# Feed-forward of two slices spread over all phases of the host slice, and weight pieces loaded two ahead

**Trace summary.** How to read it: one execution, slowest core, us unless ns; L and a number is a source line. 1 busy time by engine, 2 the same in 40 slices (tenths; PEclk the granted TensorE clock), 3 DMA queues, 4 the chain that set the end, 5 groups by cost and what they waited for, 6 DMA issues and landing times.

```text
span 2464.0 us, 53906 instructions; the slowest of 8 cores (2425.3 to 2464.0 us)
## 1 busy us (share of the span) xinstructions
PE 2178.7 (88%) x19104; PEld 639.3 (26%) x19104; DVE 1396.9 (57%) x1903; ACT 2113.5 (86%) x2257; POOL 228.1 (9%) x266
## 2 busy tenths in 40 slices
PE   4677888888779999999889999999899999997597
PEld 0122222222222222222222222222222222222242
DVE  6746777777666765233286664232577663323772
ACT  3478989899889998999989998999989989998461
POOL 3400111110100000000000000000000000000200
PEclk9889999999999999999999999999999999999687
DMA  9845555554623332333323222332333322311133
GB/s 288 290 150 182 173 160 168 171 163 151 219 74 108 113 108 86 121 121 121 133 91 112 91 73 77 120 121 102 129 104 110 111 95 106 128 60 61 52 114 109
DMA packets 62129, 311.81 MB, mean 127 GB/s; under 512 B 8112, under 2 KB 12208, under 8 KB 47536
## 3 DMA queue, kind: packets, MB, share of 16 engines
q1 hardware_dynamic: 53424, 281.10, 35.0%
q0 software_dynamic: 8448, 27.27, 2.8%
HBM read 249.61 MB, written 58.72 MB: 125 GB/s over the span
## 4 chain that ended last, share of the span: by engine, by line
ACT 34%; PE 30%; DVE 15%; DMA 10%; issue 8%; SPq 1%; ACTq 1%; DVEq 0%; POOL 0%; POOLq 0%
ACT e L564 33%; PE aux L715 12%; PE sc L640 7%; DMA wl<-w_piece 7%; PE nd L674 6%; PE sm L683 3%; DVE den L373 2%; DMA xb<-x_tok 1%; DVE tc L306 1%; PE meanps L620 1%; DVE tb L306 1%; DVE ta L300 1%; DVE den L370 1%; DMA w2q<-wo 1%; DVE st L319 1%
## 5 line engine op out<-in xcount | busy, mean ns | idle before, releaser
L564 ACT ACTIVATE e<-sc 128x1024 bf16<-128x1024 f32 x2048 | 1980.9, 1022 | 152.0 <-PE sc L640 122.6
L640 PE MATMUL sc<-kb 64*128 64x512 bf16 x4096 | 810.8, 391 | 89.1 <-ACT e L564 73.1
L674 PE MATMUL nd<-e,vb 128*32 128x512 bf16 x6400 | 499.0, 389 | 7.1 <-DVE num L357 6.1
L640 PEld LDWEIGHTS sc<-kb 64*128 64x128 bf16 x4096 | 206.7, 93 | 889.6 <-issue 888.4
L683 PE MATMUL sm<-e,ones 128*32 128x512 bf16 x4096 | 406.7, 386 | 0.0
L715 PE MATMUL aux<-xq,w1t 128*128 128x512 bf16 x1024 | 301.7, 405 | 61.8 <-DVE ta L412 26.1
L715 PE MATMUL aux<-hq,w2t 128*128 128x512 bf16 x1024 | 291.1, 397 | 0.0
L430 DVE TENSOR_SCALAR ta<-aux,b2q 128x512 f32<-128x512 f32 x24 | 18.0, 749 | 315.1 <-PE aux L715 315.1
L357 DVE COPY num<-nd 128x512 f32<-128x512 f32 x32 | 22.1, 691 | 243.1 <-PE sm L683 243.1
L674 PEld LDWEIGHTS nd<-e,vb 128*32 128x32 bf16 x6400 | 97.2, 94 | 191.4 <-issue 191.4
L674 PE MATMUL nd<-e,vall 128*32 128x512 bf16 x1792 | 144.0, 399 | 0.0
(11 more groups left out here) (87 smaller groups left out, 1373.5 us busy)
## 6 DMA issues: line engine op xcount, KB each, us to landing
vb<-Vd SPq DMA_DIRECT2D x25, 2048.0 KB, 13.3
kb<-Kd SPq DMA_DIRECT2D x24, 2048.0 KB, 10.2
xb<-x_tok SPq DMA_DIRECT2D x16, 2048.0 KB, 10.9
wl<-w_piece SPq DMA_DIRECT2D x64, 512.0 KB, 4.3
w1t<-w1q SPq DMA_DIRECT2D x128, 256.0 KB, 2.7
w2t<-w2q SPq DMA_DIRECT2D x32, 1024.0 KB, 5.0
Kd<-kb SPq DMA_DIRECT2D x8, 2048.0 KB, 7.5
Vd<-vall SPq DMA_DIRECT2D x7, 2048.0 KB, 16.2
```

What stands on the lines that cost most here:

```text
L564: a.activation(t["e"][k % NE], t["sc"][k % 2], AF.Exp, bias=t["shift"], scale=1.0).then_inc(S["exp"], 1)
L640: ins = te.matmul(t["sc"][k % 2][:, h * SW:(h + 1) * SW], kb[rows, kt * 128:(kt + 1) * 128], kb[rows, s * SW:(s + 1) * SW], start=True, st ...
L674: te.matmul(t["nd"][c:c + 32, :], vb[:, kt * 128 + c:kt * 128 + c + 32], e[:, h * SW:(h + 1) * SW], start=(kt == 0), stop=(kt == NKT - 1), ...
```

**Old kernel.**

| what | before |
|---|---|
| median of 3 runs | 2453.89 us (2449.49 to 2457.53) |
| profiled execution | 2465.53 us, slowest core's span 2464.0 us (2425.3 to 2464.0) |
| TensorE (PE) busy | 2178.7 us, 88% |
| ScalarE (ACT) busy | 2113.5 us, 86%; exps 1980.9 us in 2048 instructions |
| VectorE (DVE) busy | 1396.9 us, 57% |
| chain that ended last | ACT 34%, PE 30%, DVE 15%, DMA 10% (weight piece loads 7%) |

**Computes.**

```python
x = L0_attn_x                                   # [2, 8192, 1024] f32
def attn(x):                                    # 16 heads of 64
    xh = x.reshape(B, T, 16, 64)
    xc = xh - mean(xh, axis=1, keepdims=True)
    p = softmax(einsum('bthd,bThd->bhtT', xc, xc))
    return einsum('bhtT,bThd->bthd', p, xh).reshape(B, T, D)
def ffn(x):                                     # q(x, e, m): rounding to a small float format
    h = relu(q(q(x,4,3) @ q(w1,4,3).T + q(b1,4,3), 5, 10))
    y = q(q(h,4,3) @ q(w2,4,3).T + q(b2,4,3), 5, 10)
    return where(keep, y / 0.8, 0)
x = x + attn(layernorm(x))
x = x + ffn(layernorm(x))
```

**Patch.** The matmuls of the feed-forwards of slices 0 and 1 (in hosts 1 and 2, numbered from 0; the title's words count the hosts) are spread evenly: 480 of them over phases 26 to 261 and the last output unit's 32 over phases 265 to 282, which is phases 9 to 26 of the slice after the host. Slice 2's are spread over phases 26 to 252 in one run. The two aux PSUM buffers are taken in the order of a table, since the sums of a slice now come before the last output unit of the slice before. Weight pieces 0 and 1 are loaded before the first store of K, and each pair loads its pieces shifted by two.

```diff
-    for part, lo, hi in ((first, 26, 138), (second, 141, 252)):
-        for i, x in enumerate(part):
-            at[lo + i * (hi - lo) // len(part)].append(x)
+    at = [[] for _ in range(NPAIR * NPH)]
+    for fs in range(NS - 1):
+        work = [(fs, u, k) for u in range(NU) for k in range(last_k(u) + 1)]
+        lo = (fs + 1) * NP * NPH
+        if fs == NS - 2:
+            parts = ((work, 26, 252),)
+        else:
+            parts = ((work[:-32], 26, 261), (work[-32:], 265, 282))
+        for part, a, b in parts:
+            for i, x in enumerate(part):
+                at[lo + a + i * (b - a) // len(part)].append(x)
...
+def aux_order():
+    order = []
+    for fs in range(NS):
+        order += [("sum", fs, 0), ("sum", fs, 1)]
+        if 0 < fs < NS - 1:
+            order.append((fs - 1, NU - 1))
+        order += [(fs, u) for u in range(NU if fs >= NS - 2 else NU - 1)]
+    return {x: a for a, x in enumerate(order)}
...
     sp.wait_ge(S["s_v7"], 16 * NG)
+    for j in range(2):
+        load_wpiece(j)
     for s in range(NS):
...
             if s == 0:
-                for j in range(8):
-                    load_wpiece(p * 8 + j)
+                for j in range(p * 8 + 2, min(p * 8 + 10, 64)):
+                    load_wpiece(j)
                 continue
```

More of the change, by code:

```diff
@@ L62, with last_k, units_ending, ffn_units_after @@
 R11_K, R11_C = 2.0 ** 13, 1.25 * 2.0 ** -14
+def last_k(u):
+    return (D if u < NU1 else HF) // 128 - 1
 def ffn_schedule():
-    first = [(u, k) for u in range(NU1) for k in range(D // 128)]
-    second = [(NU1 + u, k) for u in range(NU2) for k in range(HF // 128)]
-    at = [[] for _ in range(NP * NPH)]
-    for part, lo, hi in ((first, 26, 138), (second, 141, 252)):
-        for i, x in enumerate(part):
-            at[lo + i * (hi - lo) // len(part)].append(x)
+    at = [[] for _ in range(NPAIR * NPH)]
[9 more added lines that the diff above has]
+                at[lo + a + i * (b - a) // len(part)].append(x)
     return at
 FFN_AT = ffn_schedule()
[L79 to L90, removed]
+def aux_order():
[6 more added lines that the diff above has]
+    return {x: a for a, x in enumerate(order)}
+AUX = aux_order()
+def units_ending(g):
+    return [(fs, u) for fs, u, k in FFN_AT[g] if k == last_k(u)]
+def ffn_units_after(g):
+    i = g % NPH
     if i in (0, 1):
         return []
-    phases = [ph - 1] if i > 2 else [ph - 3, ph - 2, ph - 1]
-    return [u for q in phases if q >= 0 for u in units_ending(q)]
+    return [x for q in ([g - 1] if i > 2 else [g - 3, g - 2, g - 1]) for x in units_ending(q)]
 W_PHASES = (5, 8, 11, 14, 19, 22, 25, 28)
@@ L203, in sync_program @@
             for i in range(NPH):
-                for u in units_ending(p * NPH + i):
+                for fs, u in units_ending(n * NPH + i):
                     if u + W1R < NU1:
-                        load_w1(s - 1, u + W1R)
+                        load_w1(fs, u + W1R)
                     if NU1 <= u < NU - W2R:
-                        load_w2(s - 1, u - NU1 + W2R)
-                        load_mask(s - 1, u - NU1 + W2R)
+                        load_w2(fs, u - NU1 + W2R)
+                        load_mask(fs, u - NU1 + W2R)
     fs = NS - 1
@@ L275, in gpsimd_program @@
                 for i in range(NPH):
-                    for u in ffn_unit_after(p, i):
+                    for fs, u in ffn_units_after(n * NPH + i):
                         if u >= NU1:
-                            store_y(s - 1, u - NU1)
+                            store_y(fs, u - NU1)
     attention_end(NPAIR - 1)
-    g.wait_ge(S["auxev"], (NS - 1) * (2 + NU) + 1)
+    g.wait_ge(S["auxev"], AUX["sum", NS - 1, 0] + 1)
     for ch in range(NP):
@@ L378, in ln2_stats @@
     def ln2_stats(s):
-        a = s * (2 + NU)
+        a = AUX["sum", s, 0]
         if s == 0:
@@ L385, in ln2_stats @@
         v.wait_ge(S["lnsum"], s + 1)
-        v.tensor_scalar(t["m2"], t["aux"][0], 1.0 / D, None, ALU.mult).then_inc(S["auxev"], 1)
+        v.tensor_scalar(t["m2"], t["aux"][a % 2], 1.0 / D, None, ALU.mult).then_inc(S["auxev"], 1)
         v.wait_ge(S["auxev"], a + 1)
         done(own(v.tensor_tensor(t["r2"], t["m2"], t["m2"], ALU.mult)))
-        v.scalar_tensor_tensor(t["r2"], t["aux"][1], 1.0 / D, t["r2"], ALU.mult, ALU.subtract
+        v.scalar_tensor_tensor(t["r2"], t["aux"][(a + 1) % 2], 1.0 / D, t["r2"], ALU.mult, ALU.subtract
                                ).then_inc(S["auxev"], 1)
@@ L406, in hidden @@
     def hidden(fs, u):
-        a = fs * (2 + NU) + 2 + u
+        a = AUX[fs, u]
         b = u % 2
@@ L422, in output @@
     def output(fs, u):
-        a = fs * (2 + NU) + 2 + NU1 + u
+        a = AUX[fs, NU1 + u]
         n = fs * NU2 + u
@@ L462, in vector_program @@
                 if s:
-                    for u in ffn_unit_after(p, i):
+                    for fs, u in ffn_units_after(n * NPH + i):
                         if u < NU1:
-                            hidden(s - 1, u)
+                            hidden(fs, u)
                         else:
-                            output(s - 1, u - NU1)
+                            output(fs, u - NU1)
     evacuate(NPAIR - 1)
@@ L549, in ln2_rstd @@
     def ln2_rstd(s):
-        a.wait_ge(S["auxev"], s * (2 + NU) + 2)
+        a.wait_ge(S["auxev"], AUX["sum", s, 0] + 2)
         a.activation(t["r2"], t["r2"], AF.Ln, bias=t["eps"], scale=1.0).then_inc(S["act"], 1)
@@ L568, in scalar_program @@
     fs = NS - 1
-    a0 = fs * (2 + NU) + 2
+    a0 = AUX[fs, 0]
     for ch in range(NP):
@@ L693, in ln2_sums @@
             te.wait_ge(S["auxev"], a)
-        te.matmul(t["aux"][0], t["onesf"], t["accs"], start=True, stop=True)
-        te.matmul(t["aux"][1], t["onesf"], t["accq"], start=True, stop=True).then_inc(S["lnsum"], 1)
+        te.matmul(t["aux"][a % 2], t["onesf"], t["accs"], start=True, stop=True)
+        te.matmul(t["aux"][(a + 1) % 2], t["onesf"], t["accq"], start=True, stop=True).then_inc(S["lnsum"], 1)
     def ffn(fs, u, k):
-        a = fs * (2 + NU) + 2 + u
+        a = AUX[fs, u]
         if k == 0:
@@ L732, in tensor_program @@
             if s:
-                for u, k in FFN_AT[p * NPH + i]:
-                    ffn(s - 1, u, k)
+                for fs, u, k in FFN_AT[n * NPH + i]:
+                    ffn(fs, u, k)
             scores(n, 2 * i + 1)
```

**Estimate beforehand.** ScalarE's exps were taken to set slice 0's pace, with TensorE fully busy in the hosts' loaded phases. 2453.9 - 36 (loads) - 18 (density, evictions, less the spill) gave about 2400 us, range 2368 to 2435 us.

**Outcome.** The kernel now needs 3.3% less time.

The changed kernel takes 2371 to 2376 us. Against the kernel before on the same chip its time is 0.9674 of it, 95% interval 0.9649 to 0.9699: some 80 us of 2454 are gone, where 54 were forecast.

The account below looks back on a forecast made before the run.

Parts of the forecast that it names:

- The loads: Slice 0: two weight pieces loaded before the K and V stores remove waits for late keys, 36 us.
- The caution that VectorE is near its limit in a pair: Slice 0: VectorE stays near its limit in a pair, so 36 us is taken, not all 36.8 us and more.
- The density: Two feed-forwards, 2.3 to 2.04 matmuls a phase: 223 phases gain 11 us, about 30 formerly free phases give back 3 or 4.
- The late evictions: TensorE's 26.1 us wait in three slices for hidden-unit evacuation: a third to half of two slices' share goes, some 6 us.
- The spill into the next slice: Start of slices 2 and 3: last output unit behind the normalisation delays first hidden unit and next evacuation, 1 to 3 us a slice.
- The feared chain: Slice starts: late output unit blocks in-order sync and vector queues, backlog eats the loads' gain, about 2465 us; slower 0.02.
- The last host: The last host, like the tail, was claimed to stay unchanged.

**Why the prediction was right, and smaller than the gain.**

The forecast of 2400 us was on the right side and its range, 2368 to 2435 us, held the time; the gain was sized at 54 us and came out at about 80.

**The main cause.** Two kinds of lateness of one in-order engine, VectorE, went away, and with them stops of TensorE that starved ScalarE's exps. In slice 0 VectorE stood for a weight piece whose load lay behind 2 MB stores of K and V (18.4 us from issue to landing, where the median load takes 4.3). With the loads alone moved the kernel took 2412 to 2418 us, 0.9795 of the kernel before on its chip, and slice 0 with its sums went on core 0 from 549 to 501 us. In hosts 1 and 2 (the slices into whose phases, each of two score tiles and their exps, the first two feed-forwards are mixed) hidden units were evicted late behind VectorE's normalisation of a pair of heads; with the schedule alone changed the kernel took 2415 to 2430 us, 0.9826, and each of the two hosts about 515 us instead of 531 to 532.

**The loads: right mechanism, 36 us forecast, 28 to 52 us measured by core.** The forecast took the time that TensorE's transposes waited for keys, 36.8 us on core 0, as the price, and TensorE's idle time in slice 0 did fall by as much, from 91.5 to 55.0 us. What the sum left out is that the matmuls themselves got faster: the same 4663 of them were busy for 457.9 us before and 443.0 after, 15.0 us less, at a mean granted clock of 0.95 before and 0.99 after. The two parts make the 51.5 us of core 0; on core 7 they are 16.6 and 11.8 us and make 28.4. ScalarE sets the pace in slice 0, and its own wait for scores, which stood in the same view, holds both: 52.6 us on core 0, 29.7 on core 7. And the time is that of the slowest core: before, core 0 took 549 us to the sums of slice 0 and core 7 took 525; after, all take 496 to 499. The caution that VectorE is near its limit in a pair and would keep part of the stalls was not needed: ScalarE's wait on core 0 fell to 4.2 us.

**The density: right.** Spreading a feed-forward's matmuls from 2.3 to 2.04 a phase was put at 11 us a host less 3 or 4 for the filled phases, from a price of 0.2 us a matmul. Measured: a phase with three feed-forward matmuls takes 2.16 us, one with two 1.943 us. Phases with three fell from 63 to 9 in a host, which is 54 x 0.217 = 11.7 us; some 29 phases that were free now carry two matmuls at about 0.06 us more, some 2 us back: 9.7 us a host, where 7 to 8 were forecast. With only the output units spread, host 1 took 523.4 to 525.0 us on four cores, against 531.7 to 533.1 us with the loads alone moved. The Trainium skill gives the isolated spacing of matmuls in "TensorE: Matmul & The Clock Gate", section "Back-to-back issue gap", as N / 2.4 + 2.5 ns at the full clock, an estimate of 216 ns for 512 columns; the 217 ns here agree. The same section puts a matmul of 512 columns in a sustained stream of weight loads and matmuls at about 131 ns; the 217 ns were measured in such a stream and do not bear that out. The price is not the same for each matmul: from none to two costs 0.06 us because ScalarE sets the pace of a free phase, and only the third is paid in full.

**The late evictions: right mechanism, mis-sized.** The forecast took a third to a half of the time that TensorE stood waiting for evictions of hidden units in two hosts, 6 us together. The phases in which it stood took 11.7 and 13.3 us longer in hosts 1 and 2, and 5.2 and 4.6 us of that are left: some 15 us are gone in the two hosts together. Two errors. The direct wait (8.6 us in host 1) leaves out the lower clock after a stop: a wait of 2.0 us without a fall of the clock cost 2.2 us, one of 2.1 us with it cost 3.7, one of 3.83 us with it cost 5.4. And a small widening does more than its share: from a hidden unit's 8 matmuls in 3.5 phases to 8 in 3.92 one stop of three vanishes and another shrinks to 1 us. With the units at exactly 4 phases all three were gone, and hosts 1 and 2 were 15.6 and 14.0 us shorter than with the loads alone moved, although 60 phases still carried three matmuls where 63 had before. That the stops stem from VectorE's normalisation was tried by itself: with its reciprocal replaced by an operation shorter by 2.9 us, and the matmuls where they were, all three hosts were 9.6 to 13.5 us shorter.

**The spill into the next slice: 1 to 3 us a slice forecast, some 3 us measured.** The last output unit of a feed-forward now runs in the first phases of slices 2 and 3. Their first 26 phases took 51.3 us before and 52.9 us after, with 32 matmuls more in them (about 1 us of the difference is counted above, with the filled phases). The stop at the first hidden unit, phases 28 to 30, grew from 6.2 and 6.4 us to 7.4 and 7.7. The feared chain, in which the last output unit holds up the sync and vector queues at a slice's start and costs the gain of the loads, is not there.

**The last host: unchanged, as forecast.** It took 533.0 us before and 533.7 us after on core 0, though its matmuls are now spread in one run; at 2.27 instead of 2.3 matmuls a phase its stops remain. Two small effects that the forecast did not have may cancel here: with the same spread and no spill, in the kernel with hidden units of four phases, the last host took 528.9 us on core 0 (526.5 to 534.1 by core).

**What to carry to other kernels.**

Price a stall by the wait of the engine that sets the pace, not by the first engine that waits, and add what the clock takes after it. In an in-order queue put the small loads that the next stage needs first ahead of large stores; here two pieces ahead took VectorE's wait for them from 69.7 to 4.4 us. When work is mixed into a loop whose pace another engine sets, the first matmuls of a phase can be nearly free (two cost 0.06 us here) and the next paid in full (0.217 us), so that an even spread over all phases beats the same work packed. And space the producers so that none ends behind a long operation of the engine that evicts for them.

**What was not expected of the hardware.**

TensorE's granted clock fell after stops of only 2.1 to 4.0 us: on core 0 of the kernel before it fell in eight of the nine stops behind the normalisation. A wait of 2.1 us was followed by a fall and one of 2.0 us was not; what decides is not shown. In the 4 us behind the stops of 2.5 and 3.83 us in host 1 it was 0.69 and 0.66, and they cost 4.1 us (phase 103) and 5.4 us (phase 134). The Trainium skill says in "TensorE: Matmul & The Clock Gate", section "What's actually happening", that activity releases the throttle and that idling lets the clock fall to 1.2 GHz; the windows agree.

The tail of one program took 180 us on two cores and 166 us on the six others of the same execution, at a mean granted clock of 0.74 (core 0) against 0.87 (core 4); why those two kept the lower clock longer is open.

Some of VectorE's operations took longer while GpSimd was at work: in the timeline of the stop the two 512-column operations that followed the eviction took 1.25 and 1.34 us beside GpSimd's sums of the residual. Of the 96 operations of line 415 on core 0 the 12 that ran beside GpSimd took 1.25 to 1.58 us, the other 84 0.69 us. The eviction itself (line 412), which reads PSUM, took 0.74 to 0.75 us either way.

```profile
957.04 1.25 DVE L415 SCALAR_TENSOR_TENSOR tc<-ta 128x512 f32<-128x512 f32 x1
957.70 1.49 POOL L252 TENSOR_TENSOR psq<-resid 128x512 f32<-128x512 f32 x1
958.39 1.34 DVE L416 SCALAR_TENSOR_TENSOR ta<-ta,tc 128x512 f32<-128x512 f32 x1
```

These come just behind the normalisation, and so add to VectorE's lateness; what they are worth was not tried.
